# Two normalized-tile buffers, more slots for weight sums, no barrier ahead of the FFN, and later transposes in the output projection

## The diff under test

The normalized tile gets a second buffer. In the first prefix group the value blocks run four tiles behind the key blocks, and the value slab is asked for once the key slab is in. The prefix key tiles get six buffers, and the weight sums six slots in the prefix and eight behind it. In the output projection the transposes of quantized x stand in the next tile's blocks. The barrier goes: each load of the FFN waits for what it overwrites, the first FFN input has a place of its own, and the last tile's quantization and transposes run among the first FFN blocks. The core of the diff:

```diff
-    def b_pref(g, t):
-        return 2 * (g * NT + t)
+    LAG = 4
+    ORDER = []
+    for t0 in range(NT + LAG):
+        if t0 < NT:
+            ORDER.append(("k", 0, t0))
+        if t0 >= LAG:
+            ORDER.append(("v", 0, t0 - LAG))
+    for g0 in range(1, NG):
+        for t0 in range(NT):
+            ORDER += [("k", g0, t0), ("v", g0, t0)]
+    PLACE = {key: i for i, key in enumerate(ORDER)}
...
-        cursor = qkv_at + 8192
-        kp = [sbt("kp%d" % i, [128, 512], BF16) for i in range(2)]
+        cursor = qkv_at
+        kp = [sbt("kp%d" % i, [128, 512], BF16) for i in range(6)]
         vp = [sbt("vp%d" % i, [128, 512], BF16) for i in range(2)]
+        ms_pre = mst + [sbt("msp%d" % i, [128, 1024]) for i in range(3)]
+        xnb.append(sbt("xnb1", [128, D], BF16))
+
+        cursor = xt_at
+        ms_own = mst + [sbt("mso%d" % i, [128, 1024]) for i in range(5)]
 
         cursor = ms_at
         ints = sbt("ints", [128, 256], I32)
...
+        def sum_slot(i):
+
+            if i < SUM_U0:
+                return ms_pre[i % 6], ms_pin[i % 6], i // 6 + 1
+            j = i - SUM_U0
+            return ms_own[j % 8], ms_oin[j % 8], j // 8 + 1
...
+                back = 6 if i < SUM_U0 else 8
                 if i == 0:
                     sync.wait_ge(const_rdy, 1)
-                if i >= 3:
-                    if (i - 3) % 2 == 0:
-                        sync.wait_ge(ms_dve, (i - 3) // 2 + 1)
+                if i == SUM_U0:
+                    sync.wait_ge(ms_dve, SUM_U0 // 2)
+                    sync.wait_ge(ms_act, SUM_U0 // 2)
+                if i == SUM_U0 + 3:
+                    sync.wait_ge(xn_rdy, 2 * NT)
+                    sync.wait_ge(tr_rdy, 4 * NT)
+                if i >= back and not SUM_U0 <= i < SUM_U0 + 8:
+                    if (i - back) % 2 == 0:
+                        sync.wait_ge(ms_dve, (i - back) // 2 + 1)
                     else:
-                        sync.wait_ge(ms_act, (i - 3) // 2 + 1)
-                sync.dma_start(out=mst[i % 3][:, :], in_=sum_src(i)).then_inc(ms_in[i % 3], 16)
+                        sync.wait_ge(ms_act, (i - back) // 2 + 1)
+                slot, landed, _ = sum_slot(i)
+                sync.dma_start(out=slot[:, :], in_=sum_src(i)).then_inc(landed, 16)
...
-            sync.drain().then_inc(stage_done, 1)
-            sync.wait_ge(stage_done, NENG)
+
 
             for j in range(IC):
                 if j >= NSTG:
                     sync.wait_ge(tn_rdy, j - NSTG + 1)
+                else:
+                    sync.wait_ge(o_done, 4 * (NT - 1) + j + 1)
                 sync.dma_start(out=stg[j % NSTG][:, :], in_=wgu[j]).then_inc(stg_in[j % NSTG], 16)
 
...
+            pool.wait_ge(x_in[0], 16)
             load_slab(0)
-            load_slab(1)
...
+            pool.wait_ge(slab_in[0], 16)
+            load_slab(1)
+            pool.wait_ge(blk_done, b_k(0, 10))
+            load_slab(2)
+            pool.wait_ge(blk_done, b_v(0, 9))
+            load_slab(3)
+            r = 4
             while r < 2 * NG + 3:
...
                 pool.wait_ge(x2_rdy, t + 1)
                 pool.dma_start(out=x2_s[t * 128:(t + 1) * 128, :], in_=xr[t % 2][:, :]).then_inc(x2_st[t % 2], 16)
-                if t % 4 == 0 and t > 0:
+                if t % 4 == 1 and t > 1:
                     store_xq(pool, t // 4 - 1)
-            store_xq(pool, NSUP - 1)
-            pool.dma_start(out=os_s[0:1, :].rearrange("o (t p) -> p (o t)", p=128),
-                           in_=cols[:, CO_OS:CO_OS + NT], allow_slow_non_contiguous=True).then_inc(xq_st, 16)
-            pool.wait_ge(xq_st, 16 * (NSUP + 1))
-            pool.wait_ge(x2_st[0], 16 * NT // 2)
-            pool.wait_ge(x2_st[1], 16 * NT // 2)
-            pool.drain().then_inc(stage_done, 1)
-            pool.wait_ge(stage_done, NENG)
+                if t == NT - 2:
+
+                    pool.wait_ge(yg_rdy, NT)
+                    pool.wait_ge(xq_st, 16)
+                    pool.dma_start(out=xq0[:, :], in_=xq_s[0]).then_inc(xq_in, 16)
+                    pool.wait_ge(os_st, 16)
+                    pool.dma_start(out=SBG[:, :], in_=os_s[0:1, 0:G].broadcast_to([128, G])).then_inc(sbg_in, 16)
 
             def load_x_of(s):
...
-            load_x_of(0)
             for j in range(IC):
                 pool.wait_ge(tn_rdy, j + 1)
                 if j >= 2:
                     pool.wait_ge(tn_st[j % 2], 16 * (j // 2))
                 pool.dma_start(out=tgu_s[j], in_=ring[j % NRING][:, :]).then_inc(tn_st[j % 2], 16)
+                if j == 3:
+                    store_xq(pool, NSUP - 1)
                 if j == IC // 2:
 
+                    pool.wait_ge(xq_st, 16 * NSUP)
+                    pool.wait_ge(os_st, 16 * NSUP)
+                    pool.wait_ge(x2_st[0], 16 * NT // 2)
+                    pool.wait_ge(x2_st[1], 16 * NT // 2)
+                    pool.wait_ge(xn2_rdy, NT)
                     pool.dma_start(out=xq1[:, :], in_=xq_s[1]).then_inc(xq_in, 16)
...
                 seq(vector.reciprocal(out=c_(CO_RSTD + p), in_=c_(CO_RSTD + p)))
-                if i > 0:
-                    vector.wait_ge(tr_rdy, 2 * i)
-                vector.tensor_scalar(out=xnb[:, :], in0=xt[p][:, :], scalar1=c_(CO_LMV + 2 * p),
+                if i > 1:
+                    vector.wait_ge(tr_rdy, 2 * (i - 1))
+                vector.tensor_scalar(out=xnb[p][:, :], in0=xt[p][:, :], scalar1=c_(CO_LMV + 2 * p),
                                      scalar2=c_(CO_RSTD + p), op0=ALU.subtract, op1=ALU.mult).then_inc(xn_rdy, 1)
...
             decays()
             ln_stats(1)
             ln_norm(0)
-            for g in range(NG):
+            ln_norm(1)
+            ln_stats(2)
+            for t in range(NT + LAG):
+                if t + 2 < NT:
+                    ln_norm(t + 2)
+                if t + 3 < NT:
+                    ln_stats(t + 3)
+                if t >= LAG:
+                    v_prefix(0, t - LAG)
+            for g in range(1, NG):
                 for t in range(NT):
-                    if g == 0:
-                        if t + 2 < NT:
-                            ln_stats(t + 2)
-                        if t + 1 < NT:
-                            ln_norm(t + 1)
                     if g == 2 and t == NT - 1:
                         ln_stats(NT)
                     if g == 3:
+                        ln_norm(NT + t)
                         if t + 1 < NT:
                             ln_stats(NT + t + 1)
-                        ln_norm(NT + t)
                     v_prefix(g, t)
                     if g > 0 and t == 1:
                         state_out(g - 1)
...
                     vector.tensor_tensor(out=sg[n % 2][:, :], in0=psg, in1=SBG[:, :], op=ALU.mult).then_inc(sg_rdy, 1)
+
+                    if n == 0:
+                        quant_scale(NT - 1)
+                    if n == 1:
+                        quant_clip(NT - 1)
                     pull(count, r)
                     if s == 1:
...
-                b, n = b_pref(g, t), g * NT + t
+                b, n = b_k(g, t), g * NT + t
                 scalar.wait_ge(blk_done, b + 1)
-                if n >= 2:
-                    scalar.wait_ge(kv_used, n - 1)
-                scalar.copy(out=kp[n % 2][:, :], in_=bank[b % 3]).then_inc(act_ev, 1)
+                if n >= 6:
+                    scalar.wait_ge(kv_used, n - 5)
+                scalar.copy(out=kp[n % 6][:, :], in_=bank[b % 3]).then_inc(act_ev, 1)
...
             ln_root(0)
             ln_root(1)
             ln_out(0)
-            for g in range(NG):
+            ln_out(1)
+            ln_root(2)
+            k_prefix(0, 0)
+            for t in range(1, NT):
+                if t + 2 < NT:
+                    ln_root(t + 2)
+                if t + 1 < NT:
+                    ln_out(t + 1)
+                k_prefix(0, t)
+            for g in range(1, NG):
                 for t in range(NT):
-                    if g == 0 and t + 2 < NT:
-                        ln_root(t + 2)
                     if g == 2 and t == NT - 1:
                         ln_root(NT)
                     if g == 3 and t + 1 < NT:
                         ln_root(NT + t + 1)
                     k_prefix(g, t)
-                    if g == 0 and t + 1 < NT:
-                        ln_out(t + 1)
                     if g == 3:
                         ln_out(NT + t)
                     if g in (1, 2):
...
-            for t in range(NT + 1):
+            for t in range(NT):
                 if t > 0:
                     x2_norm(t - 1)
-                if t < NT:
-                    o_out(t, 0)
+                o_out(t, 0)
                 if t > 0:
                     x2_round(t - 1)
-                if t < NT:
-                    o_out(t, 1)
-                    if t + 1 < NT:
-                        y_out_t(t + 1)
-                    o_out(t, 2)
-                    o_out(t, 3)
-                    scalar.wait_ge(ov_rdy, t + 1)
```

(157 more changed lines are left out.)

18 lines of the change are left out of this document (4 added, 14 removed).

## What the kernel has to compute

```python
# attention with a fixed decay per head (a retention), 16 heads of 128
h = layernorm(x); q, k, v = h @ wq.T, h @ wk.T, h @ wv.T
scores = (q @ k.T) * SCALE * gamma ** |i - j| * causal      # no softmax
y = layernorm(scores @ v) * ln_w + ln_b
x = x + layernorm((y * silu(h @ wg.T)) @ wo.T)
# FFN with ternary weights and 8-bit activations, I = 8192
quant_w(w) = clip(round(w / mean|w|), -1, 1) * mean|w|      # one mean per matrix
quant_a(a) = round(a * 128 / max|a|), per token, clipped, and scaled back
f = layernorm(x)
m = silu(quant_a(f) @ quant_w(w_gate).T) * (quant_a(f) @ quant_w(w_up).T)
x = x + layernorm(quant_a(walsh_hadamard(m)) @ quant_w(w_down).T)
```

## Baseline

| what | value |
|---|---|
| median of three runs | 5302.55 us (5151.57 to 5465.32) |
| the profiled execution's own time | 5151.95 us |
| its span, slowest core | 5150.4 us |
| TensorE matmuls busy | 4519.2 us (88%) |
| VectorE busy | 2406.7 us (47%) |
| ScalarE busy | 1417.8 us (28%) |
| mean granted TensorE clock of that core | 0.952 of full speed |
| chain that ended last | TensorE 54%, DMA 27%, VectorE 11% |

### One profiled run, no edit

The page is one execution under the profiler, slowest core; times in us unless marked ns, Lnnn a source line. Parts: engine busy times, 40 slices in busy tenths (PEclk is TensorE's granted clock), DMA queues, the critical chain, the costliest instruction groups (busy, mean ns, idle before and its releaser), DMA issues.

```text
span 5150.4 us, 61457 instructions; the slowest of 8 cores (5128.5 to 5150.4 us)
## 1 busy us (share of the span) xinstructions
PE 4519.2 (88%) x22290; PEld 2098.5 (41%) x22290; DVE 2406.7 (47%) x2972; ACT 1417.8 (28%) x2137; POOL 353.9 (7%) x597
## 2 busy tenths in 40 slices
PE   4888898988989688489899989878999989999998
PEld 2334444544444344233334434333444434444443
DVE  3323433434432288445567538773344553436411
ACT  1222222333333244255564434001111001110001
POOL 0000000000001100000122222000000000000000
PEclk8999999999989899699999999989999999999999
DMA  6588347577678844399997787223222232222352
GB/s 139 136 215 222 109 125 182 172 184 180 176 184 230 234 153 174 105 320 325 324 332 225 242 227 232 100 70 120 75 74 89 74 115 90 74 74 74 85 167 86
DMA packets 180295, 838.70 MB, mean 163 GB/s; under 512 B 23072, under 2 KB 23072, under 8 KB 158752
## 3 DMA queue, kind: packets, MB, share of 16 engines
q1 hardware_dynamic: 123696, 576.77, 36.8%
q0 software_dynamic: 56304, 258.00, 18.9%
HBM read 784.34 MB, written 109.07 MB: 173 GB/s over the span
## 4 chain that ended last, share of the span: by engine, by line
PE 54%; DMA 27%; DVE 11%; issue 4%; ACT 2%; POOL 0%; DVEq 0%; POOLq 0%; SPq 0%; ACTq 0%
PE PA L1453 16%; PE PA L1650 10%; PE PA L1654 9%; DMA tgu_s<-ring 9%; PE PA L1681 8%; DMA mst<-wgu 6%; PE PB L1681 4%; DMA td_s<-tdo 4%; DMA mst<-wd 2%; PE PT L1681 2%; PE PS L1681 2%; DMA xt<-x_own 2%; DVE cols L761 1%; DMA xt<-x_pref 1%; DMA out<-x2h 1%
## 5 line engine op out<-in xcount | busy, mean ns | idle before, releaser
L1650 PE MATMUL PA<-xq,ring 128*128 128x512 bf16 x4096 | 942.7, 384 | 115.6 <-DVE ring L1131 110.3
L1453 PE MATMUL PA<-slab,X 128*128 128x512 bf16 x4096 | 938.0, 388 | 40.7 <-ACT kp L1215 26.5
L1654 PE MATMUL PA<-xq,ring 128*128 128x512 bf16 x4096 | 925.8, 379 | 0.0
L1650 PEld LDWEIGHTS PA<-xq,ring 128*128 128x128 fp8e4 x4096 | 399.4, 99 | 621.4 <-issue 163.3
L1453 PEld LDWEIGHTS PA<-slab,X 128*128 128x128 bf16 x4096 | 402.9, 100 | 518.5 <-issue 85.6
L1654 PEld LDWEIGHTS PA<-xq,ring 128*128 128x128 fp8e4 x4096 | 400.8, 98 | 483.3
L1681 PE MATMUL PA<-ring,reg 128*128 128x512 fp8e4 x2048 | 449.2, 382 | 15.6 <-DMA ring<-td_s 13.4
L1453 PE MATMUL PA<-X,slab 128*128 128x512 bf16 x2048 | 457.5, 381 | 0.0
L795 DVE TENSOR_REDUCE acols<-mst 128x1 f32<-128x1024 f32 x192 | 231.1, 1213 | 425.2 <-DMA mst<-wgu 224.1
L1157 DVE TENSOR_TENSOR sg<-PA,SBG 128x512 f32<-128x512 f32 x256 | 176.3, 689 | 383.8 <-PE PA L1650 383.4
L1166 DVE TENSOR_TENSOR hb<-sg,PA 128x512 bf16<-128x512 f32 x256 | 175.6, 686 | 353.9 <-PE PB L1621 205.7
(11 more groups left out here) (185 smaller groups left out, 3722.1 us busy)
## 6 DMA issues: line engine op xcount, KB each, us to landing
mst<-wgu SPq DMA_DIRECT2D x256, 512.0 KB, 5.6
stg<-wgu SPq DMA_DIRECT2D x64, 2048.0 KB, 24.3
ring<-tgu_s SPq DMA_DIRECT2D x192, 512.0 KB, 3.4
mst<-wd SPq DMA_DIRECT2D x128, 512.0 KB, 5.8
tds<-wd POOLq DMA_DIRECT2D x128, 512.0 KB, 6.5
ring<-td_s SPq DMA_DIRECT2D x128, 512.0 KB, 3.5
xt<-x_own SPq DMA_DIRECT2D x32, 1024.0 KB, 5.0
tgu_s<-ring POOLq DMA_DIRECT2D x64, 512.0 KB, 15.7
```

The source lines that it names most:

```text
L1453: m = pe.matmul(out=bank[b % 3], lhsT=lhsT, rhs=rhs, start=(k == 0), stop=(k == FC - 1), skip_group_check=True)
L1650: m = pe.matmul(out=psg, lhsT=wt[:, k * 128:(k + 1) * 128], rhs=xs[:, k * G:(k + 1) * G], start=(k == 0), stop=(k == FC - 1), skip_group_c ...
L1654: m = pe.matmul(out=psu, lhsT=wt[:, D + k * 128:D + (k + 1) * 128], rhs=xs[:, k * G:(k + 1) * G], start=(k == 0), stop=(k == FC - 1), skip ...
```

## Timing with the edit

Change in run time: -4.1%.

The changed kernel took 4937.37 and 4946.34 us, 0.9586 of the kernel before (95% interval 0.9559 to 0.9612), so it is 4.1% faster.

The account below looks back on a forecast made before the run. TensorE was taken to bound most changed parts, its waits priced: 30 + 35 + 20 + 60 + 25 + 70 = 240 us, less 20, so 5152 - 220 = 4932 us. Likeliest 4930 us, range 4860 to 5060.

Parts of the forecast that it names:

- collisions: Whole kernel: 20 us taken off the 240 us of savings for new collisions.
- The second buffer: Prefix: a second normalized-tile buffer should save 35 us over the 32 tiles, most of it beside the own tiles.
- The start: Kernel start: first key slab loaded alone, value slab held back, so key blocks begin about 30 us earlier.
- The sums: Deeper sum slots: save 20 of 26.5 us up to 660 us; eight slots hide about 60 us in the attention.
- The slabs that were feared to come late: Strongest way to end slower: more sum loads take bandwidth, fourteen slabs come 25 us late, ending at 5362 us.
- The output projection: Output projection: of 54.2 us waiting for the quantized tile, without the last tile, 25 us counted; VectorE soon limits.
- The FFN's start: At the FFN: last-tile and first-ternary-tile waits shrink, the transfer-bound stage behind starts earlier; about 70 us.

## Review

### Why the prediction was wrong, and which of its parts held

**The main cause.** The kernel is 4.1% faster mainly because TensorE waits less in the attention half, for two reasons. First, with six and eight slots for the weight sums instead of three, ScalarE and VectorE stop less for pieces that have not landed, and TensorE waits less behind them: with three slots put back alone, the kernel took 98 to 122 us more than the changed kernel with only one normalized-tile buffer on the same chip (4966 us; that buffer made next to no difference, as shown below), and TensorE's wait for ScalarE in the attention was 96.7 us instead of 37.5 us. Second, VectorE now normalizes the present tile ahead of taking the next one's statistics: with the old order alone put back, the first prefix group (with the start) and the fourth took 76 us more (391.2 instead of 314.8 us), and the kernel was 2.0% faster than before instead of 4.1%.

**The time: the level that it was counted from.** The sum, 240 us of savings less 20 us for collisions, was taken off 5152 us, the time of the one profiled execution, and a range of 4860 to 5060 us was put around the 4930 us that came out. This is the step that failed for the time. The three runs of the kernel before had a median of 5302.55 us and were spread over 314 us, and the range was 200 us wide; the median of the six runs after is 5174.9 us, outside it. From 5302.55 us the same sum gives 5083 us. The saving came near: the lowest runs, 5151.57 and 4937.37 us, lie 214 us apart, where 220 us were forecast. That this sum is close is luck, as its terms show.

**The second buffer: wrong cause.** The forecast gave 30 us to the first key slab loaded alone and 35 us to the second normalized-tile buffer, neither worked out. Start, first and fourth group gave 85 us, but with one buffer again the fourth group took 139.3 us against 138.4 us. The step that failed was to read TensorE's wait for a normalized tile as a lack of buffers for it. What VectorE waited for was x: a load of x is released by a normalization, and the statistics that need it stood in front of the next normalization, so each round held a whole load. VectorE's own waits showed it before the change, 80.3 us in 14 waits for x in the fourth group; the forecast looked at TensorE's waits alone. The swap of the two calls stands in the diff, but no term of the sum is for it.

**The start: over-sized.** The first key block was to begin about 30 us earlier; on core 5 it began at 27.2 us instead of 34.3 us, and at 34.0 us with the old start put back. With the slabs loaded together and no lag, start and first group took 181 to 187 us on six of eight cores, against 169 to 177 us on cores 5 to 7 of the changed kernel. That is nearer to 10 us than to 30 us. The other two cores took 31 and 39 us more, at a granted TensorE clock of 0.81 from 80 to 208 us, where the six had 1.00.

**The sums: right, and under-sized.** In the attention 60 us of TensorE's wait of 92.1 us for ScalarE were forecast to go. On core 5 that wait fell by 58 us, from 95.4 to 37.5 us, and the stage by 79 us: TensorE's other waits there fell by 13 us, and its matmuls took 7 us less, at a granted clock of 0.97 instead of 0.93. Of the 20 us forecast for the second and third group 18.8 us came, but only 7 us went again with three slots; whether the six key-tile buffers brought the rest was not tested. The slabs that were feared to come late did not: no wait for a slab is among TensorE's waits behind the start.

**The output projection: the wrong sign.** 25 us less were forecast and 33 us more came. The step that failed was to count TensorE's 73.0 us of waiting for the quantized tile as time to gain. They were off the path: VectorE and ScalarE set the tile's time, as the forecast said of VectorE ("so it soon becomes the limit"). What it did not look at was where the change puts ScalarE's copies: between the casts that VectorE needs, instead of at the end of the tile. With these copies moved to ScalarE's idle time, the stage took 324.5 us on the same core, against 356.3 us with the change and 323.2 us before. The page "TensorE: Matmul & The Clock Gate" of the Trainium skill states, under "Architectural detail: the array is 16× 32×32, not 1× 128×128", that ScalarE and VectorE take their instructions strictly in order; the trace agrees, with a cast that was ready and stood behind a copy that waited 5.67 us for a store.

**The FFN's start: right, and over-sized.** 70 us were forecast, because the stage behind the gap is bound by transfers and would simply start earlier. It is (the DMA engines were 0.98 busy from 2203 to 2725 us before, the first gate and up of core 5), and the gap fell by 60 us, but the stage took 9 us more, so 51 us came. Of the kernel's time the barrier itself carries the smaller part: with it put back the kernel took 15 to 22 us more than 4966 us, with a gap of 65 us on core 1, where the kernel before had 84 us. Most of these 19 us go with the early load of the first FFN input, which that run kept: from the first weight load to the first FFN matmul 17 us passed there, and 32 us before, when the input and its row of scales were loaded at the same time and the row landed 3 us ahead of that matmul.

**The sum.** Forecast: 240 us less 20 us for collisions. On core 5 the parts give 104 + 79 - 33 + 51 + 4 = 205 us: the prefix with the start, the attention, the output projection, the FFN's start, and what lies behind. Against the forecast these are 19 us more, 19 us more, 58 us less, 19 us less and 4 us more. The total was near because the errors cancelled: the output projection's loss took the place of the collisions, and the attention and the first loops gave more than forecast.

### What to carry to other kernels

When an engine waits for a tile, look at what the tile's producer waited for before adding a buffer: in an in-order queue one early wait for a load holds up work that was ready, and swapping two calls did here what a second buffer did not. When a copy moves to another place in a queue, price it by what stands behind it there, and put it where that engine waits anyway. A wait that vanishes from the list is a gain only if the stage got shorter.

### What the runs showed of the hardware

- A small transfer took long behind a large one, with other large ones beside them. The row of scales for the first FFN group (256 KB into SBG) was issued at 1956.7 us, right behind the 2 MB of the first FFN input on the same queue and shortly after the first of the 2 MB weight loads on another; the input landed after 27.0 us and the row after 33.6 us. In the run with the barrier, whose weight loads came 58 us later, the same pair took 10.2 and 11.6 us (core 1). Where no input went directly ahead of it, for the second group, the row took 3.7 us. VectorE's wait for it, on core 5 of the changed kernel:

```profile
1956.66 0.55 POOL L677 DMA_DIRECT2D SBG<-os_s  x1
...
1990.34 0.49 DVE L1204 TENSOR_SCALAR SBG<-SBG,cols 128x512 f32<-128x512 f32 x1 [11.70 <-DMA SBG<-os_s]
1991.28 4.50 DVE L1191 TENSOR_SCALAR ring<-stgi 128x4096 fp8e4<-128x4096 int32 x2 [0.45 <-DVE SBG L1204]
1993.83 4.34 PE L1739 MATMUL PA<-xq,ring 128*128 128x512 bf16 x11 [24.51 <-DVE ring L1191]
```

  The first ternary tile stands behind that row in VectorE's queue, so it is the end of the gap that was left. Issuing it earlier was not tried.
- In one die two cores can run at another granted clock than the other two: with the old start, from 80 to 160 us, it was 0.81 on cores 4 and 5 and 1.00 on cores 6 and 7, all four with TensorE busy throughout.
- TensorE's granted clock followed its waiting in these stretches of core 5. In the output projection it was 0.91 before (1900 to 2100 us), 0.88 after, and 0.93 with the copies moved (both 1720 to 1920 us), with TensorE busy 166, 155 and 169 of 200 us.
